# A graph network kernel: the first layer's end in four groups of tiles

## The diff under test

The 49 tiles of the loop are cut into groups of 13 (13, 13, 13 and 10). GpSimd, which had nothing to do here, adds the bias row of the batch norm. The row norm's factors are made group by group. While VectorE normalises a group, it also takes the products of the next; TensorE computes the product of tile i + 13 between the turning of tile i and the next layer's product of tile i - 1. The root of the degrees is taken behind ScalarE's loop, and the second layer's bias row is added to X one tile at a time in the scatter stage.

```diff
+ZG = 13
...
+        def z_group(g):
+            return range(g * ZG, min(T, (g + 1) * ZG))
...
+            for t in range(T):
+                pool.wait_ge(sm("z_v"), t + 1)
+                gp.tensor_tensor(tile(X, t), tile(X, t), bias[:, 2, :], ALU.add).then_inc(sm("z_shifted"), 1)
...
-            for t in range(T):
+            def z_product(t):
                 if t >= 2:
                     pe.wait_ge(sm("z_v"), t - 1)
                 to_nodes(bank[t % 2], wt["d"], tile(H, t)).then_inc(sm("z_product"), 1)
 
-
+            for t in z_group(0):
+                z_product(t)
             pe.wait_ge(sm("weights_in"), 16)
             for i in range(T + 1):
                 if i < T:
@@ -678,6 +688,8 @@
                     if i >= 2:
                         pe.wait_ge(sm("y1_xT"), i - 1)
                     turn(bank[2 + i % 2], tile(X, i)).then_inc(sm("y1_turned"), 1)
+                if i + ZG < T:
+                    z_product(i + ZG)
...
-            root(std[:, :], rstd[:, :], 3)
-            root(dis[:, :], deg[:, :], 4)
-
             for i in range(T + 1):
                 if i < T:
+                    if i % ZG == 0:
+                        here = z_group(i // ZG)
+                        root(std[:, here[0]:here[-1] + 1], rstd[:, here[0]:here[-1] + 1], 3 + i // ZG)
...
+            root(dis[:, :], deg[:, :], 3 + NZ)
...
-            def layer_norm(n):
-                st = ln_stats.rearrange("p (t c) -> p t c", c=6)
-                tt(mean[:, :], st[:, :, 1], st[:, :, 4], ALU.add)
-                tt(ln_w[:, 0, :], st[:, :, 1], st[:, :, 4], ALU.subtract)
-                link(tt(ln_w[:, 1, :], st[:, :, 2], st[:, :, 5], ALU.add))
-                ts(mean[:, :], mean[:, :], 0.5, None, ALU.mult)
-                link(stt(ln_w[:, 2, :], ln_w[:, 0, :], 0.25, ln_w[:, 0, :], ALU.mult, ALU.mult))
-                link(stt(rstd[:, :], ln_w[:, 1, :], 1.0 / D, ln_w[:, 2, :], ALU.mult, ALU.add))
-                link(ts(rstd[:, :], rstd[:, :], EPS, None, ALU.add))
+            def layer_norm(n, tiles=range(T)):
+                cut = slice(tiles[0], tiles[-1] + 1)
+                st = ln_stats.rearrange("p (t c) -> p t c", c=6)[:, cut, :]
+                mean_, rstd_, w0, w1, w2 = mean[:, cut], rstd[:, cut], ln_w[:, 0, cut], ln_w[:, 1, cut], ln_w[:, 2, cut]
+                tt(mean_, st[:, :, 1], st[:, :, 4], ALU.add)
+                tt(w0, st[:, :, 1], st[:, :, 4], ALU.subtract)
+                link(tt(w1, st[:, :, 2], st[:, :, 5], ALU.add))
+                ts(mean_, mean_, 0.5, None, ALU.mult)
+                link(stt(w2, w0, 0.25, w0, ALU.mult, ALU.mult))
+                link(stt(rstd_, w1, 1.0 / D, w2, ALU.mult, ALU.add))
+                link(ts(rstd_, rstd_, EPS, None, ALU.add))
                 ask_root(n)
-                link(nc.vector.reciprocal(rstd[:, :], std[:, :]))
+                link(nc.vector.reciprocal(rstd_, std[:, cut]))
...
-            for i in range(T + 2):
-                if i < T:
-                    dve.wait_ge(sm("z_product"), i + 1)
-                    stt(tile(X, i), tile(XR, i), 2.0, bank[i % 2][:, 0:D], ALU.mult, ALU.add).then_inc(sm("z_v"), 1)
-                if 1 <= i <= T:
-                    t = i - 1
-                    dve.wait_ge(sm("z_v"), t + 1)
-                    tt(tile(X, t), tile(X, t), bias[:, 2, :], ALU.add).then_inc(sm("z_shifted"), 1)
-                if i >= 2:
-                    t = i - 2
-                    dve.wait_ge(sm("z_shifted"), t + 1)
-                    last = row_stats(t, tile(X, t))
-            link(last)
-            layer_norm(3)
+            def z_rows(t):
+                dve.wait_ge(sm("z_product"), t + 1)
+                stt(tile(X, t), tile(XR, t), 2.0, bank[t % 2][:, 0:D], ALU.mult, ALU.add).then_inc(sm("z_v"), 1)
+
+            def z_stats(t):
+                dve.wait_ge(sm("z_shifted"), t + 1)
+                return row_stats(t, tile(X, t))
+
+            lag = 2
+            for i in range(ZG + lag):
+                if i < ZG:
+                    z_rows(i)
+                if i >= lag:
+                    last = z_stats(i - lag)
+            for g in range(NZ):
+                link(last)
+                layer_norm(3 + g, z_group(g))
+                ahead = z_group(g + 1)
+                for i in range(ZG + lag):
+                    if i < len(z_group(g)):
+                        t = g * ZG + i
+                        normal(t, tile(X, t)).then_inc(sm("ln0_rows"), 1)
+                    if i < len(ahead):
+                        z_rows(ahead[i])
+                    if 0 <= i - lag < len(ahead):
+                        last = z_stats(ahead[i - lag])
             link(ts(deg[:, :], deg[:, :], 1.0, None, ALU.add))
-            for t in range(T):
-                normal(t, tile(X, t)).then_inc(sm("ln0_rows"), 1)
-            ask_root(4)
+            ask_root(3 + NZ)
             link(nc.vector.reciprocal(dis[:, :], dis[:, :]))
             dve.wait_ge(sm("b_in"), 16)
-            for t in range(T):
-                dve.wait_ge(sm("y1_turned"), t + 1)
+
+            def seed_row(t):
+                if t == 0:
+                    dve.wait_ge(sm("y1_turned"), T)
                 tt(tile(X, t), tile(X, t), bias[:, 1, :], ALU.add).then_inc(sm("seed_rows"), 1)
...
+                if i % 4 == 3 and i // 4 < T:
+                    seed_row(i // 4)
...
+                dve.wait_ge(sm("seed_rows"), t1)
```

More of the change, by code:

```diff
@@ L193, in landing @@
             return sm(f"gathered{g}"), 16 * (n * each + sum(size(kk) for kk in range(g, k + 1, GROUPS)))
+        NZ = -(-T // ZG)
+        def z_group(g):
+            return range(g * ZG, min(T, (g + 1) * ZG))
         def before_stage(n):
@@ L892, in _ @@
                 clear_rows(g)
-            root(std[:, :], rstd[:, :], 5)
+            root(std[:, :], rstd[:, :], 4 + NZ)
             act.wait_ge(sm("ln1_own"), T)
@@ L916, in _ @@
             gcn(1)
-            root(bn_s[:, 1, :], bn_s[:, 0, :], 6)
-            root(E1[:, 5 * D:6 * D], E1[:, 3 * D:4 * D], 7)
+            root(bn_s[:, 1, :], bn_s[:, 0, :], 5 + NZ)
+            root(E1[:, 5 * D:6 * D], E1[:, 3 * D:4 * D], 6 + NZ)
             act.wait_ge(sm("gcn_rows"), 2 * T)
@@ L921, in _ @@
             gcn(2)
-            root(std[:, :], rstd[:, :], 8)
+            root(std[:, :], rstd[:, :], 7 + NZ)
             act.wait_ge(sm("ln2_rows"), T)
@@ L938, in _ @@
                     last.then_inc(sm("ffn_gelu"), 1)
-            root(std[:, :], rstd[:, :], 9)
+            root(std[:, :], rstd[:, :], 8 + NZ)
         @block.vector
@@ L1311, in _ @@
             link(last)
-            layer_norm(5)
+            layer_norm(4 + NZ)
             for i in range(T + 1):
@@ L1356, in last_layer_constants @@
                 if q == 4:
-                    dve.wait_ge(sm("roots"), 7)
+                    dve.wait_ge(sm("roots"), 6 + NZ)
                     link(nc.vector.reciprocal(bn_s[:, 1, :], bn_s[:, 1, :]))
@@ L1396, in _ @@
             link(last)
-            layer_norm(8)
+            layer_norm(7 + NZ)
             for t in range(T):
@@ L1418, in _ @@
             link(last)
-            layer_norm(9)
+            layer_norm(8 + NZ)
             for t in range(T):
```

## What the kernel has to compute

```python
# first layer (L0), n x 256
h = _bn(x @ w1.T + b1, g1, beta1)
agg = segment_sum(h[src], dst, num_segments=n)
conv = agg @ wr.T + br + h @ wroot.T
h = gelu(conv)
out = _bn(h @ w2.T + b2, g2, beta2) + x
x = _layernorm(x + out)          # mean and variance of each row
# second layer (L1)
support = x @ W
gathered = support[edge_col] * edge_val[:, None]
out = segment_sum(gathered, edge_row, num_segments=n) + b
x = _layernorm(x + out)
```

## Where the time went without the edit

| what | before |
|---|---|
| median of 3 runs | 7444.11 us (7442.27 to 7449.34) |
| profiled execution, own time | 7437.84 us |
| profiled execution, span | 7435.7 us |
| TensorE matmul busy | 4573.4 us, 62% |
| VectorE busy | 2671.3 us, 36% |
| ScalarE busy | 871.3 us, 12% |
| GpSimd busy | 5125.2 us, 69% |
| mean granted TensorE clock | 0.796 |
| chain that ended last | GpSimd 60%, issue 22%, TensorE 9%, VectorE 5% |
| granted clock, 1340 to 1388 us, TensorE 44.97 of 48 us busy | 1.00 |
| granted clock, 1390 to 1405 us, TensorE 3.47 of 15 us busy | 0.51 |
| granted clock, 1408 to 1456 us, TensorE 48.00 of 48 us busy | 1.00 |
| granted clock, 1600 to 1700 us, TensorE 65.72 of 100 us busy | 0.85 |

### Profiler output for the unedited kernel

One profiled execution on the slowest core, in us unless ns is written; L12 is line 12 of the kernel. 1 busy time (PEld: TensorE's weight loads), 2 busy tenths in 40 slices (PEclk: granted clock), 3 DMA queues, 4 the chain that ended last, 5 costly groups with the idle time before them and its releaser, 6 DMA issues.

```text
span 7435.7 us, 63502 instructions
## 1 busy us (share of the span) xinstructions
PE 4573.4 (62%) x16396; PEld 3337.9 (45%) x16396; DVE 2671.3 (36%) x5936; ACT 871.3 (12%) x2038; POOL 5125.2 (69%) x4804
## 2 busy tenths in 40 slices
PE   4555569866666663355567555557655565555557
PEld 2434459655445452244445444435434444333336
DVE  6532112665555554421112111113111115444445
ACT  0000002232222221000002000002000000000002
POOL 5777750088888885477774777775777764777774
PEclk9787779988888886677778777778777787677778
DMA  2333344066666667433333333333333335666661
GB/s 76 95 103 104 105 120 142 12 72 71 72 71 72 71 72 146 145 104 105 105 105 104 105 105 105 105 105 111 105 105 105 105 93 157 190 193 195 193 193 54
DMA packets 498575, 817.14 MB, mean 110 GB/s; under 512 B 96849, under 2 KB 366969, under 8 KB 498233
## 3 DMA queue, kind: packets, MB, share of 16 engines
q0 software_dynamic: 300288, 615.29, 37.2%
q1 hardware_dynamic: 197944, 197.76, 8.3%
HBM read 652.40 MB, written 160.28 MB: 109 GB/s over the span
## 4 chain that ended last, share of the span: by engine, by line
POOL 60%; issue 22%; PE 9%; DVE 5%; DMA 2%; SPq 0%; ACT 0%; DVEq 0%; POOLq 0%; ACTq 0%
POOL ring L433 48%; POOL sums_by_src L455 13%; PE acc L494 3%; PE acc L499 2%; DMA ring<-table_x,idx_dst 2%; PE acc L575 1%; DVE X L1102 1%; DVE H L962 1%; PE high L494 1%; PE high L499 1%; DVE ring L1083 1%; PE high L485 1%; PE acc L485 0%; DVE onehot L1073 0%; DVE stats L1099 0%
## 5 line engine op out<-in xcount | busy, mean ns | idle before, releaser
L575 PE MATMUL acc<-ring,onehot 128*128 x8320 | 2928.8, 514 | 2245.2 <-DVE onehot L1073 2229.9
L575 PEld LDWEIGHTS acc<-ring,onehot 128*128 128x128 f32 x8320 | 2031.4, 255 | 3140.4 <-issue 2775.9
L433 POOL DMA_INDIRECT ring<-table_g,idx_dst x2346 | 2233.1, 952 | 960.6 <-issue 713.7
L1073 DVE TENSOR_TENSOR onehot<-iota_row,dl_dst 128x512 f32<-128x512 f32 x1040 | 719.7, 693 | 3163.4 <-SPq L237 3020.4
L455 POOL DMA_INDIRECT sums_by_src<-ring,E x782 | 1208.1, 1545 | 640.9 <-ACT high L875 403.2
L433 POOL DMA_INDIRECT ring<-table_x,idx_dst x782 | 827.6, 1058 | 328.0 <-issue 317.0
L433 POOL DMA_INDIRECT ring<-in_x_dram,idx_dst x782 | 780.8, 998 | 283.7 <-issue 253.2
L717 PE MATMUL high<-H,ring 128*128 x1664 | 548.9, 487 | 447.5 <-ACT high L875 443.0
L717 PEld LDWEIGHTS high<-H,ring 128*128 128x128 f32 x1664 | 377.5, 238 | 544.1 <-issue 483.4
L819 ACT COPY H<-acc 128x256 f32<-128x256 f32 x196 | 72.9, 372 | 3916.0 <-PE acc L575 3916.0
L1287 DVE TENSOR_SCALAR ring<-acc,E 128x128 f32<-128x128 f32 x832 | 284.0, 403 | 573.6 <-PE acc L503 573.6
(11 more groups left out here) (251 smaller groups left out, 2817.2 us busy)
## 6 DMA issues: line engine op xcount, KB each, us to landing
E<-in_edge_attr_dram SPq DMA_DIRECT2D x781, 128.0 KB, 3.0
ring<-table_g,idx_dst POOLq DMA_INDIRECT x2346, 2.8
sums_by_src<-ring SPq DMA_DIRECT2D x4, 6272.0 KB, 40.5
ring<-sums_by_src SPq DMA_DIRECT2D x48, 512.0 KB, 5.3
table_g<-H SPq DMA_DIRECT2D x147, 128.0 KB, 1.7
ring<-in_x_dram,idx_dst POOLq DMA_INDIRECT x782, 2.8
sums_by_src<-ring,E POOLq DMA_INDIRECT x782, 3.8
ring<-table_x,idx_dst POOLq DMA_INDIRECT x782, 3.5
```

The source lines that it names most:

```text
L433: pool.indirect_dma_start(out=ring_v[:, b % SLOTS, 0:D], out_offset=None, in_=table[name][:, :], in_offset=bass.IndirectOffsetOnAxis(ap=id ...
L575: pe.matmul(acc4[:, ds(to, width)], onehot[:, (q * BATCH + j) % ONEHOTS, :], ring[:, ds(slot, width)], start=False, stop=True, skip_group_ ...
L1073: last = tt(onehot[:, s:s + BATCH, :], iota_row[:, :].unsqueeze(1).to_broadcast((P, BATCH, P)), dl_ap[which][:, q * BATCH:(q + 1) * BATCH] ...
```

## On the chip

New time over old: 1.0039, so close to no change.

| what | after |
|---|---|
| median | 7476.01 us (7473.63 to 7479.05, 8 runs) |
| the kernel before, timed again beside it | 7446.43 us (7442.27 to 7454.9, 8 runs) |
| ratio after to before | 1.0039, 95% interval 1.0028 to 1.005 |
| profiled execution, own time and span | 7475.31 us, 7473.5 us |
| TensorE matmul busy | 4591.2 us, 61% |

The change costs 0.39%, 29 us. First the two profiles are set against each other by marks that both have. The loops are measured from the first product with `wt["d"]` to the first comparison of the scatter stage (line 1287 before, 1316 after), the scatter stage from its first to its last indirect DMA.

A forecast was written before the change was run, and what follows sets the result against it. The prediction took the TensorE-VectorE ring to bound the loops: 36 steps 91 us, group 0 18, group ends 9, last tiles 12, together 130 to 132; root 3 more, clock 0 to 4. About 10 us slower: 7454 us, range 7440 to 7468.

The forecast's parts named there:

- the ring: Double steps, TensorE and VectorE in turn: 0.22 turning, 1.07 product and handover, 0.34, 0.34, 0.41 VectorE, 0.15 back; about 2.5 us.
- Group 0 takes about 18 us: First group's products, ahead of the 36 double steps: about 18 us, GpSimd's 0.73 us addition keeping up with a product's 0.86.
- Three group ends add about 3 us each: At three group ends in the loops: about 3 us each for shift, norm and root, 9 us.
- The last ten tiles 12 us.: End of the grouped loop, after the 36 double steps: the last ten tiles take 12 us.
- Slow clock behind the new gaps: TensorE behind the new gaps: stretches at a granted clock like the earlier 0.51 may take 0 to 4 us.
- The root of the degrees now comes after ScalarE's last row: Between loops and scatter stage: root after ScalarE's last row, VectorE's first diagonals after it; 3 us more.
- The bias additions moved into the scatter stage hide behind GpSimd's DMA issues.: Scatter stage: the moved bias additions hide behind GpSimd's DMA issues, which lead the chain of waits; no time added.
- The step that failed: GpSimd's additions in the loops: 0.73 us each, keeping up with a product's 0.86; no cost forecast for the scatter stage.
- The prediction's way to the other side: Double steps: statistics and normalisation slip under the product's 0.86 us; steps 1.94 us, 20 us less, kernel 7434 us.
- the alternative: Follow-up's rival, GpSimd's additions the main cost: without them steps under 2.5 us, scatters 1540 ns, time near 7455; no chance given.

## Review

### Why the prediction was wrong

The main cause of the measured loss is the order of VectorE's instructions in the grouped loop. In each of its 36 double steps TensorE turns a normalised tile and then makes the early product, that of the tile 13 further on. VectorE normalised a tile only after it had taken the early product of the step before, and TensorE made its next early product only after it had turned that normalised tile. This ring took 2.77 us in 27 of the steps, where TensorE's own work is 1.94, and the two loops together took 141.9 us in place of 124.7. With the normalisation written one tile further ahead, and nothing else changed, the step fell to 1.94 us, the loops to 117.5 us, and the kernel from 0.39% to 0.05% over the kernel before (interval -0.05% to 0.14%).

The second cause is in the scatter stage, which took 14.4 us more, most of it through GpSimd's additions. This is where the prediction failed: it put their effect on that stage at nothing.

The prediction had the direction and the ring, and said 7454 us with a range to 7468; measured were 7476.01, beside 7446.43 for the kernel before. So 10 us more were forecast, and 29 measured. Point by point:

- "Group 0 takes about 18 us", the 13 tiles whose products come ahead of all double steps. Right: 17.7 us from the first product to the first turning. GpSimd's addition, 0.72 us, kept up with a product's 0.87.
- "The ring is ... about 2.5 us." The mechanism was right, the size was not: 2.77 where its terms add up to 2.53. The term that was mis-sized is the normalisation, put at 0.41 us. It took 0.70, while GpSimd's addition of the tile just taken was running. With the addition on VectorE the normalisation took 0.40. (Turning took 0.28 and not 0.22, and the way back 0.06 and not 0.15.) Over the 27 steps the ring took 6.5 us more than at 2.53. The Trainium skill, SBUF — State Buffer, section "Who interferes with whom", says that such a VectorE instruction and GpSimd's can need the same port pair, and that the one issued second waits. The trace agrees in kind: the normalisation, begun 0.17 us after the addition, ended 0.15 us after it. It does not show a wait for all of the addition as reported: 0.41 us of work begun only then would have ended 0.41 us after it.
- "Three group ends add about 3 us each." Nearly right: at the first two it was 5.2 us from turning to turning, 2.4 more than a step; at the third TensorE waited 1.28 us.
- "The last ten tiles 12 us." A miscount: 36 double steps leave 13 of the 49 tiles, not ten. With the third group end they took 16.7 us, where 12 and 3 were forecast.
- Slow clock behind the new gaps, "0 to 4". There was one such stretch, ahead of the first double steps, where the granted clock was 0.54 over 6 us; the first three steps took 9.7 us, 2.1 more than three rings of 2.53. Behind the two group ends the clock was 1.00.
- "The root of the degrees now comes after ScalarE's last row ...: 3 us more." Borne out: from ScalarE's last row at 1475.41 to the first comparison at 1479.55 it was 4.1 us, where before it was 1.7.
- "The bias additions moved into the scatter stage hide behind GpSimd's DMA issues." Nearly: alone they lengthened that stage by 4.4 us in the profile (2.0 more than before in the changed kernel with GpSimd's additions taken out), and left the kernel's time at 0.9999 of before (0.9989 to 1.0008).
- The step that failed is what the prediction put at nothing: it took GpSimd's additions as free once they kept up with the products, and let the scatter stage stand as it was. That stage took 14.4 us more. GpSimd's additions are the larger part. In the kernel before with GpSimd's additions alone, the 782 scatter instructions took 1553 ns in place of 1540 and the stage 10.4 us more; with a single such addition it was 1553 ns again, the stage 10.6 us longer, and the kernel 0.16% slower (0.05% to 0.26%). With the additions back on VectorE, in the changed kernel, they took 1540 ns and the stage 12.4 us less. Why one addition sets the cost of later scatters is open.

In the profiles the loops took 17.2 us more, 7.2 beyond the 10 that were forecast, and most of that is the ring's 6.5; the other misses of a microsecond or two nearly cancel. With the scatter stage's 14.4 us it is 31.6 us; measured by the medians were 29, with an interval of 21 to 37. Of the 21.6 us that the forecast lacked there, the scatter stage is two thirds.

The prediction's way to the other side, steps of 1.94 us and a kernel 10 us faster than before, was half borne out: with the normalisation ahead the steps were 1.94 us, and yet the kernel was no faster than before, because the scatter stage still took 12.3 us more.

Against the alternative that the order mattered little and GpSimd was the main cost: with GpSimd's additions taken out of the changed kernel, it was still 0.33% slower than before, and its steps 2.81 us. The gain that the grouping was able to give, 7.2 us in the loops with the better order, was then given back by the scatter stage. With both repairs, normalisation ahead and the addition on VectorE, the kernel came out level with before (1.0001) and not ahead: the additions on VectorE made group 0 slower and the gaps at two group ends longer, 3.43 us in place of 3.03, and in its profile TensorE ran behind the first of them at a granted clock of 0.54 for 6 us, where it had 1.00 with GpSimd's additions. That the longer gap is what slowed the clock is not shown.

### What to carry to other kernels

When two engines feed each other inside one loop, add up the ring, not each engine's work: on an engine that runs in order, put the instruction that the other is waiting for ahead of the one that waits for the other. Here one line's move was worth 24 us of 142. And when an idle engine gets a small job, look at all of its later work too: an addition of 0.72 us on GpSimd made each of 782 later instructions 13 ns longer. In the kernel before, with only that job moved, the scatter stage took 10.4 us more, and the loops 5.9 less.

### What the runs showed of the hardware

- After one elementwise addition on GpSimd, its indirect DMAs that add to DRAM took at least 1553 ns in place of 1540. This held in all four kernels with such an addition, and in none of the four without. GpSimd's fills, iotas and selects at the start (0.1 to 0.9 us each), which all eight kernels have, did not do it. Whether executing the addition or holding it in the program is what counts is open. The Trainium skill, Perfetto Trace Analysis, section "GPSIMD Engine Instruction", advises to treat GpSimd's spans as unreliable and to go by start-to-start spacing; by spacing the longer spans are real: from one scatter's start to the next it was 1.850 us on average before and 1.863 with one addition, and the stage is 10.6 us longer. The gathers from DRAM kept a shortest of 940 to 942 ns in all eight kernels.
- VectorE's additions of 128 x 256 in the scatter stage lengthened the scatters that they overlapped: 1.58 to 1.62 us on average over 48 of them in each of five kernels, where the others of the same kernel took 1.54 to 1.56.
- VectorE's normalisation of 128 x 256 took 0.41 us alone and 0.70 when it began under GpSimd's addition. When it began 0.16 us ahead of the addition it kept its 0.41, and the addition took 0.83 us in place of 0.72, as in the changed kernel's second step, shown below. The statistics and the pass that reads PSUM stayed at 0.42 beside such additions.

```profile
1357.62 0.41 DVE L1117 TENSOR_SCALAR X<-X,mean,rstd 128x256 f32<-128x256 f32 x1
1357.78 0.83 POOL L454 TENSOR_TENSOR X<-X,bias 128x256 f32<-128x256 f32 x1 [5.24 <-DVE X L1261]
```

- Gaps of 3.0 to 3.4 us on TensorE were followed by a slower clock in some cases only. Over the 6 us behind them it was 1.00, 1.00, 1.00 and 0.72 after the four gaps of 3.03 us, and 1.00, 0.72, 0.54 and 0.72 after the four of 3.43 us. In the changed kernel both gaps of 3.03 us cost no clock; its gap of 3.99 us behind group 0's products was followed by 0.54, and one of 4.00 us in the kernel with the normalisation ahead by 0.72.
